# Causal attention: two pairs of heads to a period, k taken by VectorE, q of both in one bank and k of both in another

**Profile.** One profiled execution on the slowest core, in us unless ns is written; L12 is line 12 of the kernel. 1 busy time (PEld: TensorE's weight loads), 2 busy tenths in 40 slices (PEclk: granted clock), 3 DMA queues, 4 the chain that ended last, 5 costly groups with the idle time before them and its releaser, 6 DMA issues.

```text
span 1045.9 us, 17726 instructions
## 1 busy us (share of the span) xinstructions
PE 884.8 (85%) x6398; PEld 583.0 (56%) x6398; DVE 678.0 (65%) x2575; ACT 456.6 (44%) x1037; POOL 290.0 (28%) x267
## 2 busy tenths in 40 slices
PE   4999998899999999998989981666913499899998
PEld 3677776566766666666656560223402342677647
DVE  3656556776667666656656359999999654645352
ACT  4656556565556464644144453223322153213460
POOL 0757663078687776860000000000000000000000
PEclk9999999999999999999999996888755598959999
DMA  7820000000000000000000000000000000000000
GB/s 238 159 65 2 1 1 1 1 1 1 2 1 1 1 1 1 1 1 1 1 2 2 2 1 1 1 1 1 1 1 2 2 1 1 1 1 2 2 1 21
DMA packets 25480, 13.65 MB, mean 13 GB/s; under 512 B 13097, under 2 KB 23729, under 8 KB 25394
## 3 DMA queue, kind: packets, MB, share of 16 engines
q1 hardware_dynamic: 25394, 12.52, 4.9%
HBM read 11.99 MB, written 0.52 MB: 12 GB/s over the span
## 4 chain that ended last, share of the span: by engine, by line
PE 67%; DVE 26%; ACT 3%; issue 2%; DMA 1%; POOL 1%; DVEq 0%; SPq 0%; ACTq 0%; POOLq 0%
PE PS L596 6%; PE PS L573 6%; PE PS L564 6%; PE PS L1521 5%; PE PS L93 4%; DVE w_found L2074 4%; DVE w_R L2017 4%; PE PS L584 3%; PE PS L325 3%; PE PS L340 2%; PE PS L554 2%; PE PS L1581 2%; PE PS L371 2%; PE PS L1530 2%; DVE w_R L2015 2%; DVE w_found L2072 2%
## 5 line engine op out<-in xcount | busy, mean ns | idle before, releaser
L785 POOL TENSOR_SCALAR wide_probs<-wide_probs,wide_inv 128x512 f32<-128x512 f32 x124 | 191.6, 1562 | 103.7 <-DVE wide_inv L673 103.7
L748 ACT ACTIVATE wide_probs<-PS,wide_nmax 128x512 f32<-128x512 f32 x128 | 87.0, 686 | 92.7 <-DVE wide_nmax L663 92.6
L519 POOL TENSOR_SCALAR wide_probs<-wide_probs,wide_inv 128x256 f32<-128x256 f32 (+1 forms) x128 | 96.0, 769 | 64.2 <-DVE wide_inv L429 64.2
L93 PE MATMUL PS<-constants 128*128 128x256 f32 x326 | 90.3, 405 | 6.6 <-DVEq L98 6.6
L663 DVE TENSOR_REDUCE wide_nmax<-PS 128x2 f32<-128x1024 f32 x64 | 75.5, 1220 | 13.0 <-PE PS L564 13.0
L573 PEld LDWEIGHTS PS<-constants,wide_probs 128*128 128x128 f32 x512 | 57.2, 141 | 29.5 <-issue 28.8
L93 PEld LDWEIGHTS PS<-constants 128*128 128x128 f32 x326 | 59.1, 199 | 22.1 <-DVEq L98 9.0
L1852 PE MATMUL PS<-w_up_or_diagonal,constants 128*128 128x512 f32 (+2 forms) x44 | 29.8, 767 | 47.5 <-DVE w_up_or_diagonal L2008 47.5
L573 PE MATMUL PS<-constants,wide_probs 128*128 128x128 f32 x512 | 68.2, 276 | 1.1 <-DVE wide_pT L667 1.1
L483 ACT ACTIVATE wide_probs<-PS,wide_nmax 128x256 f32<-128x256 f32 (+1 forms) x128 | 53.1, 421 | 28.6 <-DVE wide_nmax L419 28.6
L667 DVE COPY wide_pT<-PS 128x512 f32<-128x512 f32 x64 | 44.3, 692 | 30.6 <-PE PS L573 28.2
(11 more groups left out here) (442 smaller groups left out, 1976.8 us busy)
## 6 DMA issues: line engine op xcount, KB each, us to landing
ctx_by_lane<-ctx_dram SPq DMA_DIRECT2D x4, 256.0 KB, 7.0
top_w<-L_ffn_W_dram SPq DMA_DIRECT2D x2, 512.0 KB
constants<-constants_dram SPq DMA_DIRECT2D x1, 679.0 KB, 5.6
x<-x_dram SPq DMA_DIRECT2D x1, 512.0 KB, 4.4
l0x_wq<-L_xattn_Wq_dram SPq DMA_DIRECT2D x1, 512.0 KB, 8.9
l0x_wk<-L_xattn_Wk_dram SPq DMA_DIRECT2D x1, 512.0 KB, 5.5
l0x_wv<-L_xattn_Wv_dram SPq DMA_DIRECT2D x1, 512.0 KB, 6.8
l0x_bv<-L_xattn_bv_dram SPq DMA_DIRECT2D x1, 512.0 KB, 4.7
```

The lines of the kernel that those rows point to most:

```text
L93: pe.matmul(self.PS[:, bank, 0:2 * P].rearrange("p (a d) -> p a d", a=2), self.ident, self.ident.unsqueeze(1).to_broadcast((P, 2, P)), sta ...
L519: scaled = pool.tensor_scalar(probs, probs, self.inverse(n)[:, qt, h:h + 1], None, ALU.mult)
L748: act.activation(self.probs(n, qt, h), PS[:, self.S[qt][h], :], ACT.Exp, bias=w.nmax[:, (2 * n + qt) % 4, h:h + 1], accum_out=w.sums[:, n ...
L785: scaled = pool.tensor_scalar(probs, probs, self.inverse(n, qt)[:, h:h + 1], None, ALU.mult)
```

**Timings so far.**

| | us |
|---|---|
| three timed runs | 1054.56, 1053.8, 1040.25 (median 1053.8) |
| profiled execution, whole | 1047.74 |
| its span, first to last instruction | 1045.9 |
| causal attention on TensorE, first q to last output product | 16.72 to 173.91 |
| TensorE busy over the span | 884.8 (85%) |
| VectorE, ScalarE, GpSimd busy | 678.0, 456.6, 290.0 |
| mean granted TensorE clock | 0.909 |

**Reference program.**

```python
q = (queries @ Wq + bq).reshape(b, l, H, DK)      # b=4, l=256, H=16, DK=64
k = (keys @ Wk + bk).reshape(b, s, H, DK)
v = (values @ Wv + bv).reshape(b, s, H, DV)
scores = jnp.einsum('blhe,bshe->bhls', q, k)
causal = jnp.triu(jnp.ones((l, s), bool), k=1)
scores = jnp.where(causal[None, None], -jnp.inf, scores)
A = jax.nn.softmax(scale * scores, axis=-1)
out = jnp.einsum('bhls,bshd->blhd', A, v).reshape(b, l, H * DV)
return out @ Wo + bo
...
x = x + _L0_xattn_ref(_layernorm(x, axis=-1), ctx_1024, ctx_1024, ...)
```

**Patch.** A period takes two pairs ("a couple", numbered m, 16 in all). TensorE makes q of both pairs in the two halves of bank 6 and k of both in the two halves of bank 7 (`qk_products`); v of both shares bank 6 with q, and the values of both share bank 7 with k. VectorE takes k as well as q; ScalarE's `take_k` goes. v of both pairs is taken by one 128x512 operation, and so are the values. The transposes have banks 4 and 5 alone. Buffers for q, maxima, sums and inverses are doubled. The scaling of the first two pairs is done by VectorE (`scale`), the rest stays with GpSimd.

```diff
-    T, QK, O = (4, 5), 6, 7
-    V = T[1]
+    T, QV, KO = (4, 5), 6, 7
...
+        def qk_products(m):
+            if m:
+                pe.wait_ge(w.q_sb, 2 * m)
+            if m >= 2:
+                pe.wait_ge(w.v_sb, 2 * max(m - 2, 1))
+            for n in (2 * m, 2 * m + 1):
+                pe.matmul(self.half(self.QV, n), self.wq[:, n % 8 * P:n % 8 * P + P], k.yT[:, n // 8 * L:n // 8 * L + L],
+                          start=True, stop=True).then_inc(w.q_ps, 1)
+            if m:
+                pe.wait_ge(w.k_sb, 2 * m)
+            if m >= 4:
+                pe.wait_ge(w.nm, 2 * (m - 3))
+            for n in (2 * m, 2 * m + 1):
+                pe.matmul(self.half(self.KO, n), self.wk[:, n % 8 * P:n % 8 * P + P], k.ctxT[:, n // 8, 0:L],
+                          start=True, stop=True).then_inc(w.k_ps, 1)
...
+        def v_products(m):
+            if m == 0:
+                pe.wait_ge(self.wvo_in, 64)
+                pe.wait_ge(w.q_sb, 4)
             else:
-                pe.wait_ge(self.wvo_in, 64)
...
+                pe.wait_ge(w.q_sb, min(2 * m + 6, pairs))
...
-        for n in range(self.PAIRS):
-            turn(n)
-            if n + 3 < self.PAIRS:
-                scores(n + 3)
-            if n + 4 < self.PAIRS:
-                qk_product(n + 4)
-            if n + 1 < self.PAIRS:
-                v_product(n + 1)
-            if n == self.PAIRS - 1:
-                out_product(B - 1, range(7), self.last_out())
-            if n >= 8 and n % 8 == 0:
-                pe.wait_ge(w.k_sb, n + 5)
-                out_product(n // 8 - 1, range(8), (PS[:, self.QK, 0:P], PS[:, self.QK, P:L]))
-            values(n)
-        out_product(B - 1, (7,), self.last_out())
+        for m in range(self.COUPLES):
+            turn(2 * m)
+            if m + 3 < self.COUPLES:
+                qk_products(m + 3)
+            if m == self.COUPLES - 1:
+                out_product(B - 1, range(6), self.last_out())
+            turn(2 * m + 1)
+            ends = m >= 4 and m % 4 == 0
+            if ends:
+                pe.wait_ge(w.q_sb, min(2 * m + 8, pairs))
+                out_product(m // 4 - 1, range(8), (PS[:, self.QV, 0:P], PS[:, self.QV, P:L]))
+            elif m + 1 < self.COUPLES:
+                v_products(m + 1)
+            if m + 2 < self.COUPLES:
+                scores(m + 2)
+            if ends:
+                v_products(m + 1)
+            values(m)
+        out_product(B - 1, (6, 7), self.last_out())
...
+        def take_k(m):
+            v.wait_ge(w.k_ps, 2 * m + 2)
+            for n in (2 * m, 2 * m + 1):
+                v.tensor_scalar(self.kT(n), self.half(self.KO, n), self.bk[:, n % 8:n % 8 + 1], None, ALU.add).then_inc(w.k_sb, 1)
...
+        for m in range(self.COUPLES):
+            if m:
+                take_values(m - 1)
+            take_turned(2 * m)
+            if m + 3 < self.COUPLES:
+                take_q(m + 3)
+            if m + 1 < self.COUPLES:
+                invert(2 * m + 2)
+            if m + 3 < self.COUPLES:
+                take_k(m + 3)
+            take_turned(2 * m + 1)
...
-        def take_k(n):
-            act.wait_ge(w.q_sb, n + 1)
-            act.activation(w.kT[:, n % 2, 0:L], PS[:, self.qk_bank(n), L:2 * L], ACT.Identity, bias=self.bk[:, n % 8:n % 8 + 1]).then_inc(w.k_sb, 1)
...
-        for n in range(self.PAIRS):
+        for n in range(2, self.PAIRS):
             pool.wait_ge(w.iv_few, n + 1)
```

More of the change, by code:

```diff
@@ L212, in __init__ @@
     def __init__(self, k):
[L213 removed]
+        self.qT = k.lb("wide_qT", [P, 4, L])
         self.kT = k.lb("wide_kT", [P, 2, S2])
@@ L302, in tensor @@
     def tensor(self, pe):
[L303 to L322, removed]
-                for h in range(2):
[L324 to L330, removed]
+        k, w, PS, ident, pairs = self.k, self.w, self.k.PS, self.k.ident, self.PAIRS
@@ L332, in turn @@
         def turn(n):
             pe.wait_ge(w.iv, n + 1)
[L334 to L338, removed]
+            for h, taken, done in ((0, w.pt_v, w.tr_v), (1, w.pt_a, w.tr_a)):
+                if n:
+                    pe.wait_ge(taken, 2 * n)
                 for i in range(3):
@@ L341, in turn @@
                 mm.then_inc(done, 2)
[L343 to L346, removed]
-            else:
-                pe.wait_ge(self.wvo_in, 64)
[L349 to L354, removed]
+        def v_products(m):
+            if m == 0:
+                pe.wait_ge(self.wvo_in, 64)
+                pe.wait_ge(w.q_sb, 4)
+            else:
+                pe.wait_ge(w.q_sb, min(2 * m + 6, pairs))
+            if m + 2 >= self.COUPLES:
+                pe.wait_ge(w.v_sb, 2 * m)
+            if m > 4 and m % 4 == 1:
+                pe.wait_ge(self.x_add, m // 4 + 1)
+            for n in (2 * m, 2 * m + 1):
+                b, r = n // 8, n % 8
+                for kt in range(2):
+                    mm = pe.matmul(self.half(self.QV, n)[:, kt * P:kt * P + P], k.ctxT[:, b, kt * P:kt * P + P], self.wv[:, r * P:r * P + P],
+                                   start=True, stop=True)
+            mm.then_inc(w.v_ps, 2)
@@ L355, in out_product, with values @@
+        def out_product(b, part, banks):
+            pe.wait_ge(w.nm, 8 * b + part[-1] + 1)
             for qt in range(QT):
-                for r in pairs:
+                for r in part:
                     mm = pe.matmul(banks[qt], w.attT[:, r, qt * P:qt * P + P], self.wo[:, r, :], start=(r == 0), stop=(r == 7))
-            if pairs[-1] == 7:
+            if part[-1] == 7:
                 mm.then_inc(w.out_ps, 1)
[L361 to L373, removed]
+        def values(m):
+            pe.wait_ge(w.v_sb, 2 * m + 2)
+            pe.wait_ge(w.k_sb, min(2 * m + 8, pairs))
+            if m + 3 >= self.COUPLES:
+                pe.wait_ge(w.nm, 2 * m)
+            pe.wait_ge(w.pt_v, 4 * m + 4)
+            pe.wait_ge(w.pt_a, 4 * m + 4)
+            for n in (2 * m, 2 * m + 1):
+                bank = self.half(self.KO, n)
+                for kt in range(2):
+                    for h in range(2):
+                        mm = pe.matmul(bank[64 * h:64 * h + 64, kt * P:L], w.v[:, m % 2, 2 * (n % 2) + kt, 64 * h:64 * h + 64],
+                                       self.turned(n, h)[:, kt * L:L + kt * P], start=(kt == 0), stop=(kt == 1))
+            mm.then_inc(w.av, 2)
```

167 lines of the change are left out of this document (94 added, 73 removed).

**Predicted.** TensorE's own instruction list was taken to bound the causal attention's middle. The terms -9.3 - 2.3 + 0.4 - 1.7 + 1.4 = -11.5 us, from a mean of 1049.1, gave 1037.6 us, range 1027 to 1047 (8 in 10).

**Effect.** The edit saved 0.83% of the run time.

The changed kernel takes 1035.37 us (median of 20 runs) against 1041.71 us (20 runs of the kernel before): a ratio of 0.9917, 95% interval 0.9891 to 0.9943. That is 5.9 to 11.4 us less, under 2% (21 us), and the time forecast was 1037.6. Slow runs, four of the kernel before above 1053 us and one of the changed kernel at 1467.58 us, are left out of the ratio; without them the means differ by 7.7 us, with the four put back by 10.1.

The account below looks back on a forecast made before the run.

Parts of the forecast that it names:

- The period: In the causal attention's middle, TensorE takes 7.56 us per two pairs against 8.18; over 15 couples -9.3 us.
- the excess: TensorE's time beyond streaming, 0.63 us per pair before, claimed paid per entry into and out of half-array work, not per matmul.
- Ends of batches: Idle time of 0.77 us before each of three output products goes, as they no longer wait for ScalarE's k: -2.3 us.
- The fill: At the stage's start TensorE's waits sum to 4.2 us against 3.81 before: +0.4 us (-1 to +2).
- The clock: The granted clock's drop to 0.66 from 28 to 33 us, around the longest idle time, goes: -1.7 us (0 to -1.7).
- The end: At the stage's end TensorE waits 3.3 us against 1.9, without q, k and scores to fill in: +1.4 us (0 to +3).
- Rival A: VectorE ends last, its chain 0.4 us late in 13 periods, so 5.2 us come back: 1042.8 us; chance 0.14.
- rival B: VectorE's reductions and copy between scores and k take twice as long and become the bound: 1068 us; chance 0.03.
- Rival C: Excess goes with the half-array matmuls, so grouping leaves 4.09 us per pair and only edges gain 2.2: 1046.9; chance 0.10.
- Rival D: TensorE's unsteady clock in the untouched later stages moves the total about 7 us either way; as more, chance 0.05.

Follow-up runs that it names:

- `busy_split`: Changed kernel plus one 128x256 matmul of constants per couple between the two pairs' value matmuls: 8.36 us per couple.
- `busy_after`: Changed kernel plus the same matmul of constants per couple, placed behind the values of both pairs: 8.07 us per couple.
- `tri_each`: Changed kernel with the triangle matmuls put back behind each pair's own scores: 7.90 us per couple, stage 149.1 us.
- `tri_first2`: Changed kernel with a couple's triangles ahead of its scores, scores cut into 128-column pieces: 7.51 us per couple, stage 144.1, one execution 1032.13 us.
- `fill_busy`: Kernel before with three matmuls of constants ahead of the first turn: clock 1.00 instead of 0.66, stage 155.7 us.
- `k_on_scalar`: Changed kernel with both k copies of a couple on ScalarE between the exponentials: 7.59 us per couple, stage 144.4 us.
- `out_late`: Kernel before with a batch's output product behind the values of the next batch's first pair: stage 154.3 us.
- `combined`: Changed kernel with triangles before scores, k on ScalarE, earlier third q and last-but-one turned copy: stage 146.2, median 1030.77 us against 1044.26, ratio 0.9854.
- `combined2`: Changed kernel with triangles before scores, k on VectorE, VectorE's fill re-ordered: stage 144.0, median 1032.62 us against 1043.22, ratio 0.9873 to the kernel before.

**Why the prediction was right, step by step.**

The sum of the prediction was -11.5 us, all in this stage; the stage lost 12.0.

- **The period.** 7.56 was predicted, 7.59 measured. That the excess goes with entries is shown in both directions: one more visit costs 0.29 to the values (`busy_split` against `busy_after`) and 0.31 to the scores (`tri_each`), one passage less gives 0.08 (`tri_first2`). Grouping saves one visit to the scores and one to the values: 0.31 and 0.29 are 0.60 of the 0.61 gained. Fifteen couples at 8.20 - 7.59 are -9.2, where -9.3 stood.
- **Ends of batches.** The idle times of 0.77 are gone, three times, as predicted (-2.3), but each end gave 1.03 (12.80 - 11.16 - 0.61), in all -3.1. Left out of the sum were the 0.16 by which a wait is longer than its idle time, and the 0.10 by which the product's first matmul is slower behind it (0.21 to the next start; 0.11 now).
- **The fill.** Idle 3.87 (1.08 + 0.97 + 1.34 + 0.48), predicted 4.2; before 3.81. The releasers are those named, VectorE's k, q, q and turned copy; the 0.2 for exponentials did not come.
- **The clock.** 1.00 from 28 to 33 us as predicted, -1.6 by `fill_busy` and not -1.7.
- **The end.** Idle 3.6 (0.61 + 0.72 + 0.71 + 0.71 + 0.85), predicted 3.3; before 1.9. Four waits came within 0.2 of their size; the one that was wrong is that for the last values, 0.71 and not 0.1: ScalarE's copy of the last turn ends it.

These make -9.2 - 3.1 + 0.1 - 1.6 + 1.7 = -12.1, against 12.0. The first couple and the last three, which the waits of the fill and the end cut up, were not priced one by one; that the sum closes does not show their shares.

Two readings of the prediction were off without harm. Its scores are not a quarter of cross-attention's columns but three eighths (384 against 1024 per head), and VectorE's list for a couple is 6.1 us (22.67 of 28 us in 7.59), not 5.7, which still left the spare times.

That the time forecast lies 2.2 us from the median measured is in part luck. Its base, 1049.1, was the mean of four executions; the median of twenty is 1041.71, 7.4 lower. And the total fell by 6.3 between the medians (5.9 to 11.4 by the interval), not by 11.5. The two errors nearly cancel. What was right for its reasons is the stage.

Rival A and rival B (VectorE ends last) fell with the two spare times of 0.6 and 0.5 us, which the prediction had at 0.5 and 0.5, and with `k_on_scalar`. Rival C fell with `tri_each` and `busy_split`. Rival D is what the total is left with. The code outside the stage is the same in all eleven kernels, and yet span less stage is 888.7 before and after, 888.4 with `tri_each`, 886.2 with `tri_first2`, 884.0 with `k_on_scalar`, 884.8 with `out_late`, 882.8 with `busy_split`, 887.8 with `busy_after`, 886.1 with `fill_busy`, 878.4 with `combined` and 891.6 with `combined2`. The shortest has the highest mean granted clock of the eleven, 0.925, the longest the lowest, 0.909 (as before had).

So the total of one execution moves by up to 13 us with no edit outside the stage, as much as the change is worth. The stage's 12.0 is read from one execution of each kernel and lies 0.6 beyond the interval of the timed runs (5.9 to 11.4 us). With the stage taken off, the medians of the timed runs leave 884.5 before (1041.71 - 157.2) and 890.2 after (1035.37 - 145.2) for all else. In the two later comparisons the kernel before leaves 887.1 and 886.0, `combined` 884.6 and `combined2` 888.6, so 5.7 is of the size of this scatter. Whether the later stages, which now begin 12 us earlier, give some of the gain back was not settled.

**What to carry to other kernels.**

Split a stage's time into streaming and the rest, and ask what the rest hangs on by comparing a second stage with longer groups of the same operations: here 0.3 us per visit to half-array work, so grouping two pairs was worth 0.6 per period with not one matmul less. Read what a change of 1% does from the stage's own stretch of the trace, say beside it what the timed totals allow, and price single terms by putting the same instruction into two places. Gains that use the same slack do not add: a copy moved between the exponentials cost nothing until another edit needed their banks earlier.

**What the runs showed of the hardware.**

- A whole-array matmul between half-array groups costs a visit, 0.29 us (`busy_split`, `busy_after`). The passage from scores (64 rows) to values (64 columns) is not free either: with nothing between them in `tri_first2` they still take 1.54 and 1.45 us by starts, against 1.29 of streaming each.
- At such a passage the weight loads do not run ahead of their matmuls: those for the values start with them at 82.98, those for v, behind whole-array work, 0.2 us ahead (82.23 and 82.44), both in the kernel before.
- A wait costs TensorE more than its idle time shows: at a batch's end 0.77 idle was 0.93 lost, since a v matmul lasts 0.27 us but follows the one before at 0.11.
- Behind idle time TensorE's first group takes 0.07 to 0.1 us longer (q products 1.10 and 1.13 instead of 1.03 us).
- Idle times of 1.08, 0.97 and 1.34 us in the fill of the changed kernel left the granted clock at 1.00 (2.4 GHz); in the kernel before it fell to 0.66 in the mean around one of 1.43, so partly to 1.2 GHz, and in `out_late` again. Three matmuls of constants there were enough to keep it.
